# First-layer attention logits: two accumulated bf16 products replaced by one fp32 product per head

## The diff under test

In the first layer, q, k, the relative terms, the masks and the maxima stay in fp32. Each head has 48 contraction rows (16 of q or k, 28 relative, 3 masks, 1 maximum). Half of the heads have their rows on partitions 0 to 47, the others on 64 to 111, and the matmuls of a group are issued in the order 0, 2, 1, 3, so that neighbours are in different halves. q and k are placed by six transfers within SBUF per image; the relative terms are turned in fp32 by nine transposes per image into `rel_turned` and placed by four transfers within SBUF. `parts` and `shift` are gone from the first layer; the second layer is as it was. The order string is unchanged. The fills of the key ring by VectorE become transfers from DRAM. The weights' columns are reordered to suit.

```diff
-            keys = con[0:R_ROWS, KEYS:KEYS + N]
-            for r in range(ATT_RING):
-                last = vec.memset(ks_ring[r][QK_ROWS:S_ROWS, :, :], 1.0)
+        q_ring = [sb(f"q_side{r}", [P, NS, N]) for r in range(REL_RING)]
+        k_ring = [sb(f"k_side{r}", [P, NS, N]) for r in range(REL_RING)]
+        rel_turned = sb("rel_turned", [P, NG * N])
...
+            for r in range(REL_RING):
+                for side in range(2):
+                    at = side * SIDE
+                    sp.dma_start(k_ring[r][at + REL_AT:at + L_ROWS, :, :], b_over(table[0:L_ROWS - REL_AT, :], NS))\
+                      .then_inc(sides_ready, 16)
+                    sp.dma_start(q_ring[r][at + MASK_AT:at + TOP_AT, :, :], b_over(table[L_ROWS - REL_AT:, :], NS))\
+                      .then_inc(sides_ready, 16)
...
+                if stage == "rel_rows":
+
+                    sp.wait_ge(*read(uses[0]))
+                    for side in range(2):
+                        at = side * SIDE + REL_AT
+                        for b in range(2):
+                            sp.dma_start(q_side(u)[at:at + 2 * WS, b * NG:(b + 1) * NG, :],
+                                         rel_turned[2 * side + b:2 * WS * GH:GH, :].rearrange("p (g n) -> p g n", g=NG))\
+                              .then_inc(qr_loaded[u], 16)
...
+                if (stage, k) == ("qk_load", 0):
+
+                    nth = OPERANDS.index(u)
+                    sp.wait_ge(*read(USES["qk", 0, u, 0][0]))
+                    if nth >= REL_RING:
+                        sp.wait_ge(*filled(USES["attn", 0, OPERANDS[nth - REL_RING], LAST_LOGITS[0]][0]))
+                    for side in range(2):
+                        at = side * SIDE
+                        sp.dma_start(q_side(u)[at:at + HD, :, :], qk[u][0:CH, side, :]).then_inc(sides_loaded[u], 16)
+                        sp.dma_start(k_side(u)[at:at + HD, 0:GH, :], qk[u][at:at + SIDE, 2, :]).then_inc(sides_loaded[u], 16)
+                        sp.dma_start(k_side(u)[at:at + HD, GH:NS, :], qk[u][CH:P, side, :]).then_inc(sides_loaded[u], 16)
...
-                tile_keys = slice(kt * WH, (kt + 1) * WH)
-                mm(out[0:WH, 0:WN], k_[:, tile_keys], q[:, 0:WN], start=True, stop=False)
-                return mm(out[0:WH, 0:WN], keys[:, tile_keys], q_rel(u)[:, h * N:h * N + WN],
-                          start=False, stop=True)
+                return mm(out[0:WH, 0:WN], side_of(k_side(u), h, L_ROWS, slice(kt * WH, (kt + 1) * WH)),
+                          side_of(q_side(u), h, L_ROWS, slice(0, WN)), start=True, stop=True)
...
-                cols = slice(tile_ * WH, (tile_ + 1) * WH)
-                mm(out[0:WH, 0:WN], q[:, cols], ks(layer, u)[0:QK_ROWS, h, 0:WN], start=True, stop=False)
-                return mm(out[0:WH, 0:WN], q_rel(u)[:, h * N:(h + 1) * N][:, cols], keys[:, 0:WN],
-                          start=False, stop=True)
+                return mm(out[0:WH, 0:WN], side_of(q_side(u), h, TOP_AT, slice(tile_ * WH, (tile_ + 1) * WH)),
+                          side_of(k_side(u), h, TOP_AT, slice(0, WN)), start=True, stop=True)
...
                 if stage == "rel_rows":
-                    pe.wait_ge(const_loaded, 16)
-                    pe.wait_ge(rel_step, (NTH["shift", 0, u] + 1) * 4)
+                    pe.wait_ge(rel_loaded[u], 16 * (2 * len(REL_PIECES) + 1))
+                    for count in inputs(uses[0]):
+                        pe.wait_ge(*count)
                     for g in range(NG):
-                        for count in inputs(uses[g]):
-                            pe.wait_ge(*count)
-                        out = big16[0:REL_ROWS, uses[g][0], :]
-                        for j in range(GH):
-                            for t, lo, hi in ((0, 0, WH), (1, WH, WN), (2, WN, N)):
-                                terms = rel_part[0:hi - lo, t, :, :].rearrange("p a (r h) -> p a r h", h=NH)
-                                last = nc.tensor.transpose(out[:, j * N + lo:j * N + hi], terms[:, :, :, g * GH + j],
-                                                           identb[0:hi - lo, 0:hi - lo])
-                        last.then_inc(full[uses[g][0]], 1)
+                        for t, lo, hi in ((0, 0, WH), (1, WH, WN), (2, WN, N)):
+                            last = nc.tensor.transpose(tile(uses[0])[0:2 * WS * GH, g * N + lo:g * N + hi],
+                                                       rel[u][0:hi - lo, t, g::NG], ident[0:hi - lo, 0:hi - lo])
+                    last.then_inc(full[uses[0][0]], 1)
...
-                        for j in range(GH):
+                        for j in ISSUED:
                             last = queries(tile(uses[0])[:, j * N:(j + 1) * N], u, k, g * GH + j, t)
```

More of the change, by code:

```diff
@@ L69 @@
 NPOS = 2 * NM + 1
-REL_ROWS = PARTS * 2 * WS
-R_ROWS = REL_ROWS + 3
+REL_AT = HD
+MASK_AT = REL_AT + 2 * WS
+TOP_AT = MASK_AT + 3
+L_ROWS = TOP_AT + 1
+SIDE, NS = 64, NH // 2
 assert all([PRODUCTS[b][0] for b in range(f, f + n * s, s)] == [p] * n for p, (f, s, n) in enumerate(QBLOCKS))
@@ L119, with place @@
 PARAMS, PACKED = _sbuf, _dram
-IDB, KEYS = 0, P
-CONSTS = KEYS + N
+def place(h):
+    g, j = divmod(h, GH)
+    return j // 2, 2 * g + j % 2
+ISSUED = (0, 2, 1, 3)
 ATTN_STEPS = (
@@ L192, with program @@
 LAST_STEP = {step[0]: step for step in ORDER}
+TOPS = [_u for _s, _k, _u, _n in ORDER if (_s, _k) == ("top_rows", 1)]
 LAST_L0 = [_u for _s, _k, _u, _n in ORDER if (_s, _k) == ("fc1", 0)][-1]
 LAST_LOGITS = {k: ATTN_STEPS[k].index(("S", NG - 1, 1)) for k in range(2)}
-def program(nc, x_in, packed, vsmall, consts, rows, y_out):
+def program(nc, x_in, packed, vsmall, consts, rows, table, y_out):
     ctx = ExitStack()
@@ L329, in program @@
         qs_loaded = [sem(f"qs_loaded{u}") for u in range(B)]
+        sides_loaded = [sem(f"sides_loaded{u}") for u in range(B)]
+        sides_ready = sem("sides_ready")
         rel_written = [sem(f"rel_written{u}") for u in range(B)]
@@ L332, in program @@
         rel_step = sem("rel_step")
+        qr_loaded = [sem(f"qr_loaded{u}") for u in range(B)]
         pad_step = [sem(f"pad_step{u}") for u in range(B)]
@@ L452, in _ @@
             for r in range(REL_RING):
-                sp.dma_start(qr[r][REL_ROWS:R_ROWS, :], rows).then_inc(init_loaded, 16)
+                for side in range(2):
[4 more added lines that the diff above has]
+                      .then_inc(sides_ready, 16)
             for n in L0_SEGMENTS:
                 load(n)
+            sp.dma_start(con[:, :], consts).then_inc(const_loaded, 16)
+            for r in range(ATT_RING):
+                sp.dma_start(ks_ring[r][QK_ROWS:S_ROWS, :, :].rearrange("p h n -> p (h n)"), rows).then_inc(const_loaded, 16)
             for stage, k, u, n in ORDER:
                 uses = USES.get((stage, k, u, n))
-                if stage == "parts":
-                    nth = NTH[stage, k, u]
+                if (stage, k) == ("parts", 1):
+                    nth = ATTENTIONS.index(u)
                     for p, step in enumerate((1, 3, 4)):
@@ L516, in _, with side_of @@
             mm = nc.tensor.matmul
-            def q_rel(u):
-                return qr[u][0:R_ROWS, :]
+            def side_of(ring, h, rows, cols):
+                side, slot = place(h)
+                return ring[side * SIDE:side * SIDE + rows, slot, cols]
             def logits(out, u, layer, h, kt):
-                q = qs(layer, u)[0:S_ROWS, h * N:(h + 1) * N]
-                k_ = ks(layer, u)[0:S_ROWS, h, :]
                 if layer == 1:
-                    return mm(out[:, 0:N], k_[:, kt * P:(kt + 1) * P], q, start=True, stop=True)
-                tile_keys = slice(kt * WH, (kt + 1) * WH)
-                mm(out[0:WH, 0:WN], k_[:, tile_keys], q[:, 0:WN], start=True, stop=False)
-                return mm(out[0:WH, 0:WN], keys[:, tile_keys], q_rel(u)[:, h * N:h * N + WN],
-                          start=False, stop=True)
@@ L533, in small_logits @@
[L533 to L537, removed]
+                    return mm(out[:, 0:N], ks(u)[0:S_ROWS, h, kt * P:(kt + 1) * P], qs(u)[0:S_ROWS, h * N:(h + 1) * N],
+                              start=True, stop=True)
@@ L539, in queries, with small_logits @@
+                return mm(out[0:WH, 0:WN], side_of(k_side(u), h, L_ROWS, slice(kt * WH, (kt + 1) * WH)),
+                          side_of(q_side(u), h, L_ROWS, slice(0, WN)), start=True, stop=True)
+            def small_logits(out, u, h):
+                small = slice(WN, N)
+                return mm(out[0:SMALL, 0:SMALL], side_of(k_side(u), h, L_ROWS, small),
+                          side_of(q_side(u), h, L_ROWS, small), start=True, stop=True)
             def queries(out, u, layer, h, tile_):
-                q = qs(layer, u)[0:QK_ROWS, h * N:(h + 1) * N]
@@ L550, in small_queries @@
[L550 to L554, removed]
+                    return mm(out[:, 0:N], qs(u)[0:QK_ROWS, h * N:(h + 1) * N][:, tile_ * P:(tile_ + 1) * P],
```

(107 more changed lines are left out.)

127 lines of the change are left out of this document (53 added, 74 removed).

## The computation

```python
attn = jnp.einsum('bqd,bkd->bqk', q * scale, k)
rq = q.reshape(-1, WS, WS, HD)
rel_h = jnp.einsum('bhwc,hkc->bhwk', rq, Rh)
rel_w = jnp.einsum('bhwc,wkc->bhwk', rq, Rw)
attn = attn + rel_h[..., None] + rel_w[:, :, :, None, :]
attn = jax.nn.softmax(attn, axis=-1)
out = attn @ v
```

## The kernel as it stood

| | before |
|---|---|
| median of 3 runs | 395.14 us |
| the profiled execution, time / span | 389.54 / 387.7 us |
| TensorE busy, matmuls | 341.5 us (88%), 2568 |
| VectorE busy | 221.3 us (57%) |
| ScalarE busy | 149.3 us (38%) |
| DMA moved | 32.57 MB, mean 84 GB/s |
| mean granted TensorE clock | 0.881 |
| VectorE, 16 splitting instructions of `shift` (98x1008) | 19.2 us |
| VectorE, 16 splitting instructions of first-layer `parts` (128x768) | 13.4 us |

### One profiled run, no edit

How to read it: one execution, slowest core, us unless ns; L and a number is a source line. 1 busy time by engine, 2 the same in 40 slices (tenths; PEclk the granted TensorE clock), 3 DMA queues, 4 the chain that set the end, 5 groups by cost and what they waited for, 6 DMA issues and landing times.

```text
span 387.7 us, 6643 instructions
## 1 busy us (share of the span) xinstructions
PE 341.5 (88%) x2568; PEld 278.7 (72%) x2568; DVE 221.3 (57%) x494; ACT 149.3 (38%) x263; POOL 39.5 (10%) x87
## 2 busy tenths in 40 slices
PE   1658699899799989998999897959879999999996
PEld 1436488779677968897887766754557577898986
DVE  4873955936761686257566488855873851430125
ACT  3323432134113335425566533407445737414230
POOL 1035100000000020011030105000102000010000
PEclk9959968855565897799999999986999999999999
DMA  8543879704660000000007204880045000000001
GB/s 257 189 139 87 234 230 348 237 1 112 170 157 0 2 4 2 0 2 3 3 2 189 57 2 122 237 229 2 4 118 129 2 2 3 3 0 22 0 2 63
DMA packets 24319, 32.57 MB, mean 84 GB/s; under 512 B 2870, under 2 KB 19930, under 8 KB 23904
## 3 DMA queue, kind: packets, MB, share of 16 engines
q1 hardware_dynamic: 22528, 29.28, 26.5%
q10 hardware_dynamic: 1760, 2.86, 2.0%
HBM read 19.05 MB, written 12.93 MB: 82 GB/s over the span
## 4 chain that ended last, share of the span: by engine, by line
PE 76%; DVE 8%; issue 6%; DMA 5%; ACT 2%; ACTq 1%; SPq 1%; DVEq 0%
PE big L712 11%; PE big L626 9%; PE big L722 7%; PE one L561 5%; PE big L590 5%; PE big L603 5%; DVE top L1030 3%; PE one L579 3%; PE big L701 3%; PE big L527 3%; PE big L529 3%; PE big L546 3%; PE big L530 2%; PE big L547 2%; DMA qs<-area 2%
## 5 line engine op out<-in xcount | busy, mean ns | idle before, releaser
L1030 DVE TENSOR_REDUCE top<-big 98x4 f32<-98x784 f32 (+1 forms) x48 | 51.3, 1094 | 41.6 <-PE big L547 28.8
L852 ACT ACTIVATE probs<-big 98x784 f32<-98x784 f32 (+1 forms) x48 | 42.9, 922 | 42.5 <-PE big L530 31.4
L712 PE MATMUL big<-area,par 128*128 128x256 f32 x192 | 43.8, 386 | 0.6 <-DVE top L1030 0.6
L712 PEld LDWEIGHTS big<-area,par 128*128 128x128 f32 x192 | 36.6, 194 | 7.2 <-issue 2.4
L626 PE MATMUL big<-con,rel_part 98*84 98x98 bf16 x144 | 34.9, 350 | 3.5 <-issue 2.0
L626 PEld LDWEIGHTS big<-con,rel_part 98*84 98x84 bf16 x144 | 28.2, 227 | 10.7 <-issue 4.4
L1100 DVE TENSOR_TENSOR x<-big,x 128x384 f32<-128x384 f32 x20 | 11.1, 554 | 43.0 <-PE big L722 33.5
L1143 POOL TENSOR_TENSOR var<-mv,eps 128x2 f32<-128x2 f32 x20 | 4.0, 202 | 288.0 <-DVE mv L930 288.0
L722 PE MATMUL big<-par,area 128*128 128x192 f32 x192 | 32.8, 327 | 0.1
L579 PE MATMUL one<-par,area 128*96 128x128 f32 x80 | 14.1, 305 | 21.3 <-DVE area L935 11.3
L722 PEld LDWEIGHTS big<-par,area 128*128 128x128 f32 x192 | 31.2, 190 | 0.7 <-issue 0.3
(11 more groups left out here) (130 smaller groups left out, 593.2 us busy)
## 6 DMA issues: line engine op xcount, KB each, us to landing
qs<-q_parts SPq DMA_DIRECT2D x8, 576.0 KB, 5.0
ks<-k_main SPq DMA_DIRECT2D x8, 384.0 KB, 5.8
rel_scratch<-area ACTq DMA_DIRECT2D x4, 660.0 KB, 5.7
q_parts<-qk_part SPq DMA_DIRECT2D x8, 288.0 KB, 2.8
k_main<-qk_part SPq DMA_DIRECT2D x8, 192.0 KB, 3.0
q_parts<-qk_part SPq DMA_DIRECT2D x8, 192.0 KB, 2.9
ks<-k_rest SPq DMA_DIRECT2D x8, 192.0 KB, 5.9
par<-packed SPq DMA_DIRECT2D x1, 1440.0 KB, 5.8
```

What stands on the lines that cost most here:

```text
L712: last = mm(tile(use)[:, m % 4 * N:(m % 4 + 1) * N], w_fc1_all[k][:, kt, m * P:(m + 1) * P], xt_all[u][:, kt, :], start=kt == 0, stop=kt == 1)
L852: nc.scalar.activation(probs[nth % 2][0:rows, kt, :, 0:cols], tile(uses[0])[0:rows, :].rearrange("p (j n) -> p j n", j=GH)[:, :, 0:cols], ...
L1030: vec.tensor_reduce(top[u][0:rows, t, g * GH:(g + 1) * GH], out[0:rows, :].rearrange("p (j n) -> p j n", j=GH)[:, :, 0:cols], AX.X, ALU.ma ...
```

## Timing with the edit

Faster: a run takes 5.0% less time than it did.

The kernel after takes 369.25 us (median of 4 runs, 367.06 to 371.06), the one before 392.44 us (median of 4 runs, 387.69 to 396.93): a ratio of 0.9497, 95% interval 0.9394 to 0.9599. The profiled execution took 367.06 us, with a span of 365.2 us. So the change brings about 23 us of the 40 that were forecast; the time lies in the range.

A forecast was written before the change was run, and what follows sets the result against it. The prediction took TensorE to bound the kernel where the change acts. Its sum was 27 (transposes) + 6 (start) + 19 (logits) - 12 (coming back) = 40 us faster, giving 354 us, range 332 to 377.

The forecast's parts named there:

- the transposes: First layer, TensorE: turning the relative terms goes from 36 bf16 to nine fp32 transposes per image, saving about 27 us.
- the start: Three fills of the key ring, 2.62 us each, leave the chain at the start; 6 us credited.
- the overlap of the logits: First-layer logits: one fp32 matmul replaces a bf16 pair; overlapping row halves gain 16 us, small windows 3 more.
- what comes back: About 12 us lost again: issue order fitted to old costs, one more transfer hop for turned terms, formerly hidden waits.
- VectorE mostly off the path: VectorE loses the splitting, some 33 us, mostly off the chain.
- The way to the other side: First layer: halves don't overlap, fp32 at half clock adds 30 us, exposed hops 25; about 400 us; slower given 0.03.

## Looking back

### Why the prediction was right, and where it was not

The forecast was 354 us (332 to 377), faster by 40 us; measured were 369.25 against 392.44 us, 23 us faster. Direction and range were right. Of the terms of the sum, the transposes came out at their size, the start was put too low, the overlap of the logits brought nothing, and what comes back was put too low.

- **Main cause of the gain: transposes.** The forecast said that 36 bf16 transposes per image would become nine fp32 ones, and that all of the 27 us saved on TensorE would reach the end. TensorE's time in them went from 34.7 to 7.1 us. Making them four times over in the new kernel added 26.5 us to TensorE and 20.9 to the end: 390.17 us instead of 369.25, nearly back to the 392 of the old kernel. So the cause was right, with four fifths of it at the end instead of all. The size has luck in it. The 1.7 us per image doesn't follow from the pitch of 0.24 us, which gives 2.1 for nine; measured were 1.8, as that pitch was one at half clock and the nine ran at full. Weighted by the clock (time at half clock counted half) the transposes cost 21.7 us before and 7.1 after, so about 13 of the 27.6 us came from the clock, which the forecast didn't have: in the kernel before it fell inside each of the four runs of 36 transposes, in which TensorE doesn't pause, and in the kernel after inside none of the runs of nine.
- **The start: 6 us credited, too small.** VectorE's three fills of the key ring stood ahead of the second image's statistics. With the fills put back alone the kernel took 381.22 us (375.97 to 384.17), 12 us more: 6.9 us of waiting, and the rest because more matmuls ran at half clock, not all of which is shown to come from the fills.
- **The logits: 19 us credited, none came. This is the step that failed.** The forecast took one fp32 matmul of 192 columns for 0.166 us, from 24 in 3.98 us. That row counts instructions, and an fp32 matmul is two: the source has 96 on such a line where the profile has 192. An fp32 logit alone thus costs twice a bf16 pair, not the same. The halves do overlap, as the forecast had it: with all heads read from one half the logits took 125.3 us instead of 61.5, and the kernel 433.09 us. But the overlap only pays the fp32 price back. Weighted by the clock, the large-window logits cost 34.6 us before and 35.7 after. The starting point was too high as well: 63 us priced every pair at half clock, where the trace of the kernel before has 46.3 us, half of it (23.4) at half clock.
- **What comes back: 12 us forecast, too little.** TensorE waits 13.4 us in three places for the turned relative terms, which now go through one more transfer. Without that transfer (the terms left out of the logits) the kernel took 349.76 us, 19.5 us less. This is an upper bound on what it costs. Much of that is the clock: logits at half clock fell from 33.8 to 16.8 us with it. In the second of the three places a wait of 5.7 us stayed even so, until the q and k rows had landed.
- **VectorE mostly off the path: right.** It is busy 43.7 us less. Of that, the fills count in the time, and so do 3.5 us of TensorE's waits ahead of the transposes that are gone, one of them right behind VectorE's last split.
- **The way to the other side** named halves that don't overlap. The mechanism was the right one to fear and its price far too low: 30 us above the bf16 pairs were named, and with all heads in one half the logits took 125.3 us, 71 more than the 54.0 of the pairs.

Set side by side, single changes to the new kernel put the transposes at 21 us and the fills at 12, and up to 19.5 us come back through the new transfer. That makes 13.5 us, not 23. Each was measured with the others in place, the runs spread over 1 to 8 us, and the waits and the clock depend on one another: with the transposes made four times over, the new waits shrank to 8.6 us. The two traces do add up to the 22.5 us between their spans: the transposes are 27.6 us shorter, the logits 7.5 longer, all other matmuls 1.9 shorter and the idle time 0.5. In the idle time, 12.3 us of new waits for the turned terms stand against 6.8 us less at the start and 6.0 less elsewhere.

### What to carry to other kernels

Before pricing a matmul by a row, divide the row's count by the count in the source: an fp32 matmul stood as two instructions here, and 0.166 us was half of one. Row halves are worth a factor of two only to those who can fill both, so their gain has to be set against what the wider type costs; here the two cancelled, and the gain came from the transposes and the start. A new wait of TensorE is to be priced by the clock behind it as well: with 7 us more idle time, most of it at the start, the kernel took 12 us more in the median, and between 7 and 15 in single executions. The same holds for transposes: more than a third of the time that 27 fewer of them per image gave back was the half clock they had run at (13 of 27.6 us).

### What the runs showed of the hardware that was not expected

Matmuls in different row halves overlapped although they were not neighbours. With heads issued as half 0, 0, 1, 1, a group of four took 1.31 us at half clock inside a long run, just as with 0, 1, 0, 1. If instructions started strictly in the order of the program, the first order could overlap only at its borders. A head is two instructions, so a group would need six steps for four. The starts show it too: with the order 0, 0, 1, 1, the first two instructions of the first group start at 44.77 and 44.79 us and the next two at 44.99 and 45.03. With all heads in one half, one instruction starts every 0.166 us in the same place. So the second half's first instruction started before the first half's second. The Trainium skill, "TensorE: Matmul & The Clock Gate", Part 3, "What overlaps and what doesn't", says that matmuls start and end in program order; the measurement doesn't fit that for matmuls in different row halves, and the measurement decides. How the array arranges it, the trace doesn't show.

A long run of transposes brought the clock down without a pause of TensorE. In the kernel before it fell from 1.0 to 0.5 inside the run of 36 bf16 transposes of each of the four images, and with nine fp32 transposes made four times over it did so again, four times in four. The runs of nine in the kernel after all kept the full clock. (Without the transfer of the turned terms one fall comes at 40.7 us, 0.1 us behind a run of nine.) That the transposes are the reason is read from these eight falls; no run had other matmuls in their place.

The clock makes small waits large. The same work of TensorE, 286 to 287 us when weighted by the granted clock, took 319.5 us in the kernel after, 326.8 with the fills put back and 326.8 with another order of heads.
